# Where small helper steps stand in the first stage of a four-layer expert and recurrent kernel

### What does this kernel compute?

```python
# layer 0, condition: two shared experts, eight routed ones of which each token takes two
h = silu(x @ s_w1[e].T) * (x @ s_w3[e].T);  shared += h @ s_w2[e].T          # e = 0, 1 (256 wide each)
s = sigmoid(concat(x, t) @ W_router.T);     gates = top 2 of s + bias, shares of s
h = gelu(x @ r_w1[e].T);                    routed += (h @ r_w2[e].T) * gates[:, e]   # e = 0..7, 128 wide
c = (shared / 2 + routed) / 4
# layer 0, ffn: each expert chooses 8 of the 32 tokens of every sequence
probs = softmax(c @ gate_w);  top_p, top_idx = top_k(probs over tokens, 8)
y = gelu(c[top_idx] @ w1[e]) @ w2[e] * top_p;   x = x + scatter_add(y)
```

### What does the change do?

Seven edits, all in the order of steps in the first stage:

- The low part of `rw2` (number 4) is made in two halves of 512 columns, one behind the low part of unit 4, one behind that of unit 5.
- `turn_gates` of the second router part moves from behind expert 5 to behind expert 4 of the loop, on TensorE; on ScalarE `x_high(2, 0)` moves from behind the store of these gates and unit 14's high part to in front of both.
- `x_low(2, 0)` on GpSimd moves from behind unit 16 to behind unit 13.
- In `chunk`, `x_low` of the next chunk moves from behind unit 3 to behind unit 6.
- The store of chunk 0's scores moves from the end of VectorE's first two chunks to behind the first unit of chunk 2.
- The gather copies are shared out: ScalarE copies `xin_high`, VectorE `xin_low` (semaphore `s_gxl`); the copies stand behind units 9, 10, 11 and behind the last one, and the four gather products behind units 7, 8, 9 and 10 instead of 7, 9, 10 and behind the last.
- The splits of experts 0 and 1 on VectorE move from behind units 10 and 11 to behind the last unit.

```diff
--- before.py
+++ after.py
@@ -469,7 +469,7 @@
-            CHOICE_CHUNK, LAST_GATHER = 5, (7, 9, 10)
+            CHOICE_CHUNK, LAST_GATHER = 5, (7, 8, 9, 10)
             def chunk(c, par, last=False):
                 n = len(UNITS)
@@ -521,16 +521,15 @@
                         store_turned(acc_bank[par][0:64, 0:P], 2)
                     if c == CHOICE_CHUNK and u == 0:
                         choice_exp(0)
-                    if last and u == 10:
-                        gather_copy(0)
+                    if last and u >= 9:
+                        gather_copy(u - 9, (0,), act, s_gx)
                 if last:
                     hidden_high(c, n - 1, units[n - 1])
-                    gather_copy(1)
-                    gather_copy(2)
+                    gather_copy(3, (0,), act, s_gx)
                 for u in range(n):
                     hidden_low(c, u)
-                    if u == 3 and not last:
+                    if u == 6 and not last:
                         x_low(c + 1, 1 - par)
                 for u, (kind, j) in enumerate(units):
@@ -543,6 +542,8 @@
                         routed_gated(c, par, j, u)
                     if u == 6:
                         chunk_store_tokens(c - 1, 1 - par)
+                    if c == 2 and u == 0:
+                        chunk_store_scores(0, 0)
                     if u == 9:
                         chunk_store_scores(c - 1, 1 - par)
                     if c == CHOICE_CHUNK - 1 and u == 10:
@@ -555,14 +556,18 @@
                         tokens_high(dve, 0, u // 4)
                     if last and u in (5, 8):
                         tokens_low(0, u // 6)
-                    if last and u >= 10:
-                        expert_split(u - 10)
+                    if last and u >= 9:
+                        gather_copy(u - 9, (1,), dve, s_gxl)
                     if c == CHOICE_CHUNK and u >= 9:
                         choice_tables(0, acc_bank[1 - par][:, P:2 * P], (u - 9,))
                     if c == CHOICE_CHUNK + 1 and u == 1:
                         choice_tables(0, None, (3,))
                     if c == CHOICE_CHUNK + 1 and u == 4:
                         choice_rows(0)
+                if last:
+                    expert_split(0)
+                    gather_copy(3, (1,), dve, s_gxl)
+                    expert_split(1)
                 if not last:
                     load_gate_rows(c + 1, 1 - par)
                 if c == 2:
@@ -610,11 +615,14 @@
                     act.wait_ge(s_sw2, 1)
                 act.copy(hl[0][:, :], w[:, :]).then_inc(s_whi, 1)
-            def split_moe_low(k):
+            def split_moe_low(k, half=None):
                 hl, w = MOE[k]
                 pool.wait_ge(s_wmoe[k], 16)
                 pool.wait_ge(s_whi, k + 1)
-                pool.tensor_tensor(hl[1][:, :], w[:, :], hl[0][:, :].bitcast(F32), ALU.subtract).then_inc(s_split, 1)
+                cols = slice(None) if half is None else slice(half * CHUNK, (half + 1) * CHUNK)
+                ins = pool.tensor_tensor(hl[1][:, cols], w[:, cols], hl[0][:, cols].bitcast(F32), ALU.subtract)
+                if half != 0:
+                    ins.then_inc(s_split, 1)
             def logits(lo, hi):
                 for i in range(lo, hi):
@@ -733,7 +741,7 @@
                     first_second(V_RO0 + j)
                     if j + 2 < NRO:
                         gate_columns(j + 2)
-                    if j == 5:
+                    if j == 4:
                         turn_gates(r_bank[1], PART1[0], PART1[1], PART1[4])
                 for j in range(NRO):
                     if j + LEAD_B < NRO:
@@ -808,9 +816,9 @@
                 for j in range(NRO):
                     first_gelu(j)
                     if j == NRO - 1:
+                        x_high(2, 0)
                         store_turned(r_bank[1][:, 0:P], 1)
                     first_high(V_RO0 + j - 1)
-                x_high(2, 0)
                 for j in range(NRO):
                     routed_gelu(1, j)
                     first_high(V_RO1 + j - 1)
@@ -986,8 +994,6 @@
                         chunk_store_tokens(0, 0)
                     if j == 6:
                         route_gates(PART2)
-                    if j == 7:
-                        chunk_store_scores(0, 0)
             def first_low(v):
                 pool.wait_ge(s_hi, v + 1)
@@ -1004,10 +1010,11 @@
                 x_low(1, 1)
                 first_low(2)
                 first_low(3)
-                split_moe_low(4)
                 for v in range(4, 2 * NUNITS):
                     first_low(v)
-                    if v == V_RO1:
+                    if v in (4, 5):
+                        split_moe_low(4, v - 4)
+                    if v == V_RO1 - 3:
                         x_low(2, 0)
             def first_chunks_sp():
@@ -1119,7 +1126,7 @@
             LEAD = 3
             U2 = 2 * E
             s_ld, s_oh, s_cs, s_ga2, s_gx = [sem("s_ld0"), sem("s_ld1")], sem("s_oh"), sem("s_cs"), sem("s_ga2"), sem("s_gx")
-            s_res, s_es = sem("s_res"), sem("s_es")
+            s_res, s_es, s_gxl = sem("s_res"), sem("s_es"), sem("s_gxl")
             s_h, s_hg, s_y2, s_y, s_ye, s_yt, s_yl, s_st, s_so = (sem(n) for n in (
                 "s_h", "s_hg", "s_y2", "s_y", "s_ye", "s_yt", "s_yl", "s_st", "s_so"))
             onehot0 = [in_x1(f"onehot0{par}", 2048 + par * 1024, 1024, F32R)[:, :] for par in range(2)]
@@ -1183,6 +1190,7 @@
                 pe.wait_ge(s_cs, 2 * (q // 2) + 2)
                 if q:
                     pe.wait_ge(s_gx, q)
+                    pe.wait_ge(s_gxl, min(q, 4))
                 for i in range(2):
                     tile = 2 * b + i
                     slots = slice(tile * SLOT_TILE, (tile + 1) * SLOT_TILE)
@@ -1191,15 +1199,17 @@
                                        chosen(g, par)[:, slots], start=True, stop=True)
                 mm.then_inc(s_ga2, 1)
-            def gather_copy(q):
+            def gather_copy(q, parts, eng, done):
+
                 g, par, b = q // 4, (q // 2) % 2, q % 2
-                act.wait_ge(s_ga2, q + 1)
+                eng.wait_ge(s_ga2, q + 1)
                 at = (par * HALF_TILES + 2 * b) * SLOT_E
-                for k in range(2):
+                cast = eng.copy if eng is act else eng.tensor_copy
+                for k in parts:
                     dst = xin(g, k).rearrange("p (e s) -> p e s", e=E)[:, :, at:at + 2 * SLOT_E]
-                    cp = act.copy(dst.rearrange("p e (i s) -> p e i s", i=2),
-                                  gather_banks(q)[k][:, :].rearrange("p (i e s) -> p e i s", i=2, e=E))
-                cp.then_inc(s_gx, 1)
+                    cp = cast(dst.rearrange("p e (i s) -> p e i s", i=2),
+                              gather_banks(q)[k][:, :].rearrange("p (i e s) -> p e i s", i=2, e=E))
+                cp.then_inc(done, 1)
             def expert_split(k):
                 e = k % E
@@ -1217,6 +1227,8 @@
                     pe.wait_ge(s_es, 2 * (g * E + e + 1))
                 if w % U2 == 0:
                     pe.wait_ge(s_gx, 4 * (g + 1))
+                if w == 0:
+                    pe.wait_ge(s_gxl, 4)
                 if w >= 4:
                     pe.wait_ge(s_hg, w - 3)
                 x_parts = [xin(g, k)[:, e * SLOT_GE:(e + 1) * SLOT_GE] for k in range(2)]
@@ -1245,9 +1257,7 @@
             for c in range(2, NCHUNK - 1):
                 chunk(c, c % 2)
             chunk(NCHUNK - 1, 1, last=True)
-            gather_product(3)
             chunk_evacuate(NCHUNK - 1, 1)
-            gather_copy(3)
             chunk_transposes(NCHUNK - 1, 1)
             chunk_scores(NCHUNK - 1, 1, last=True)
             chunk_store_scores(NCHUNK - 1, 1, last=True)
@@ -1396,7 +1406,7 @@
                     if g and u == 3:
                         slots_out(g - 1, 1)
                     if g < GROUPS - 1 and u - LEAD in GATHER_AFTER:
-                        gather_copy(4 * (g + 1) + GATHER_AFTER[u - LEAD])
+                        gather_copy(4 * (g + 1) + GATHER_AFTER[u - LEAD], (0, 1), act, s_gx)
                 if g == 0:
                     act.wait_ge(s_sum, MEANS)
                 slots_out(g, 0)
```

### Where does the old version spend its time?

The page is one execution under the profiler, slowest core; times in us unless marked ns, Lnnn a source line. Parts: engine busy times, 40 slices in busy tenths (PEclk is TensorE's granted clock), DMA queues, the critical chain, the costliest instruction groups (busy, mean ns, idle before and its releaser), DMA issues.

```text
span 579.8 us, 10309 instructions
## 1 busy us (share of the span) xinstructions
PE 557.6 (96%) x3501; PEld 480.4 (83%) x3501; DVE 438.1 (76%) x1034; ACT 367.4 (63%) x786; POOL 206.5 (36%) x198
## 2 busy tenths in 40 slices
PE   9998999998999899999999979999999999999996
PEld 7765777876877799999999867899888888888785
DVE  5966655555668779576746449989999999999966
ACT  4456667768766675454543234777777777778874
POOL 5756678787788401978000000110000000000200
PEclk9999999999999999999999999999999999999999
DMA  8634305403072212021000000000000000000001
GB/s 294 181 127 151 145 1 219 182 19 128 1 247 86 90 38 79 1 90 39 2 1 1 0 1 2 2 1 2 1 10 10 11 10 10 11 11 11 9 20 47
DMA packets 13212, 33.19 MB, mean 57 GB/s; under 512 B 3068, under 2 KB 6632, under 8 KB 12264
## 3 DMA queue, kind: packets, MB, share of 16 engines
q1 hardware_dynamic: 13160, 32.52, 15.6%
HBM read 30.24 MB, written 2.28 MB: 56 GB/s over the span
## 4 chain that ended last, share of the span: by engine, by line
PE 78%; POOL 8%; ACT 6%; DVE 5%; issue 3%; DVEq 0%; ACTq 0%
PE bank L1236 9%; PE bank L345 9%; PE bank L347 8%; PE bank L346 8%; PE bank L1606 5%; PE bank L1598 4%; PE bank L1630 4%; PE bank L1698 4%; POOL hidden_low L397 3%; PE bank L1631 3%; PE bank L1305 3%; POOL hidden_low L994 2%; PE bank L1190 1%; POOL x_low L340 1%; PE bank L1590 1%
## 5 line engine op out<-in xcount | busy, mean ns | idle before, releaser
L397 POOL TENSOR_TENSOR hidden_low<-hidden,hidden_high 128x512 fp32r<-128x512 f32 x72 | 93.8, 1315 | 30.9 <-ACT hidden_high L392 30.2
L1986 POOL CAST h_high<-h 128x256 fp32r<-128x256 f32 x15 | 7.3, 486 | 211.0 <-ACT h L1791 211.0
L462 ACT ACTIVATE bank<-bank 128x512 f32<-128x512 f32 x56 | 32.7, 583 | 33.9 <-PE bank L347 33.7
L466 DVE TENSOR_TENSOR hidden<-bank,big 128x512 f32<-128x512 f32 x56 | 38.5, 687 | 16.9 <-ACT bank L462 16.1
L392 ACT CAST hidden_high<-hidden 128x512 fp32r<-128x512 f32 x73 | 44.9, 615 | 6.3 <-DVE hidden L458 3.9
L1630 PE MATMUL bank<-taps_high,q1T 128*128 128x512 f32 x94 | 45.4, 483 | 0.2
L345 PE MATMUL bank<-xin_high,sw_high 128*128 128x256 f32 x128 | 43.8, 342 | 0.1
L1631 PE MATMUL bank<-taps_low,q1T 128*128 128x512 f32 x94 | 37.0, 394 | 0.0
L994 POOL TENSOR_TENSOR hidden_low<-hidden,hidden_high 128x512 fp32r<-128x512 f32 x24 | 30.7, 1285 | 15.5 <-ACT hidden_high L772 15.3
L346 PE MATMUL bank<-xin_low,sw_high 128*128 128x256 f32 x128 | 36.1, 282 | 0.0
L347 PE MATMUL bank<-xin_high,sw_low 128*128 128x256 f32 x128 | 35.9, 280 | 0.0
(11 more groups left out here) (277 smaller groups left out, 1796.3 us busy)
## 6 DMA issues: line engine op xcount, KB each, us to landing
big<-gates_scratch SPq DMA_DIRECT2D x7, 2048.0 KB, 7.6
w<-in_f_w SPq DMA_DIRECT2D x16, 256.0 KB, 5.7
onehot<-topi_scratch SPq DMA_DIRECT2D x8, 512.0 KB, 3.8
outT<-x SPq DMA_DIRECT2D x15, 128.0 KB, 1.8
xT<-in_xT SPq DMA_DIRECT2D x3, 512.0 KB, 7.6
hidden<-in_ffn_w SPq DMA_DIRECT2D x3, 256.0 KB, 5.3
hidden<-in_conv_w SPq DMA_DIRECT2D x3, 256.0 KB, 4.4
xT<-in_xT SPq DMA_DIRECT2D x2, 256.0 KB, 4.1
```

The lines of the kernel that those rows point to most:

```text
L397: pool.tensor_tensor(hidden_hl[u % 3][1][:, :], hidden[u % 3][:, :], hidden_hl[u % 3][0][:, :].bitcast(F32), ALU.subtract).then_inc(s_lo, 1)
L466: dve.tensor_tensor(hidden[u % 3][:, :].rearrange("p (i k) -> p i k", k=P), r_bank[j % 2][:, :].rearrange("p (i k) -> p i k", k=P), gate_r ...
```

### How long did it take before?

| | before |
|---|---|
| median of 3 runs | 581.07 us (580.97 to 581.84) |
| the profiled execution | 581.14 us, span 579.8 us |
| TensorE busy | 557.6 us, 96% of the span |
| VectorE, ScalarE, GpSimd busy | 438.1, 367.4, 206.5 us |
| chain that ended last | TensorE 78%, GpSimd 8%, ScalarE 6%, VectorE 5%, issue 3% |
| granted TensorE clock | full speed in all 40 slices of the span |

### What was predicted before the run?

TensorE was taken to bound the kernel, so only its waits in the first stage counted: 5.3 us gained less 2.0 lost in the last chunk gives 3.3, 581.14 to 577.8 us. The range was 575.6 to 580.2.

### Did it help?

The kernel needs nearly the same time, 0.47% less.

| | before | after |
|---|---|---|
| median of 6 runs | 581.23 us (580.97 to 581.84) | 578.81 us (577.97 to 579.03) |
| ratio, 95% interval | | 0.9953 (0.9941 to 0.9966) |
| the profiled execution, its span | 581.14, 579.8 us | 579.03, 577.7 us |
| TensorE busy | 557.6 us | 557.5 us |
| experts' first matmul | 200.30 us | 196.39 us |

The kernel is 2.4 us faster; 3.3 were forecast. The experts start 3.9 us earlier, but the span is only 2.1 us shorter: 1.8 us are lost behind the stage that was changed.

A forecast was written before the change was run, and what follows sets the result against it.

The forecast's parts named there:

- Term 1: First part, rw2's low part in halves: the wait before unit 4 goes, a smaller one comes at low 6; 0.7 us gained.
- Term 2: Turned gates earlier and chunk 2's token halves moved: unit 14's second product and what follows come earlier; 1.4 us gained.
- Term 3: Chunk 0's score store behind chunk 2's first unit: the wait before unit 0 at 70.60 goes; 0.99 us gained.
- Term 4: x_low behind unit 6, chunks 2 to 6: wait before unit 4 goes, 0.47 in four chunks, 0.3 in chunk 6; 2.2 gained.
- Term 5: Last chunk, gather copies and expert splits: ScalarE waits for gather product 0, delaying units 9 to 11; 2.0 us lost.
- the split beside low 11: Last chunk: VectorE's expert split running beside unit 11's low half on GpSimd costs 0.1 us.
- the last rival: Chunk 2: another wait stands behind the moved scores, so the move does nothing; 578.8 us, chance 0.08.

The follow-up runs named there:

- without edit 5: The change with the last chunk's gather copies, gather products and expert splits left as before: 575.55 us, ratio 0.9894.
- edit 5 alone: The kernel before with only the change's last-chunk part (gather copies, gather products, expert splits): 586.68 us, ratio 1.0072.

### Why was the prediction right, and where it failed?

- **Bound and place.** TensorE's waits set the time: with one edit alone, what it had gained behind its own place was still there at the experts and at the end, to 0.1 or less.
- **Term 1**, 0.7: 0.73 in after, 0.78 alone. The wait moved to low 6, as worked out; it is 0.98 there (0.82 and 0.16 for the start spacing), where 1.2 was forecast.
- **Term 2**, 1.4: 1.37, and 1.36 alone. The wait before unit 14, forecast at 0.6, is 0.45 (0.29 and 0.16 for the start spacing).
- **Term 3**, 1.0: 1.00, and 1.09 alone.
- **Term 4**, 2.2: 2.4 and 2.31. Only chunk 6 was mis-sized: 0.3 was taken, and 0.47 came. Low 7 is ready in time, but nothing is left of the 0.2 to spare that was worked out: it ends 0.05 ahead of unit 7's product in each chunk, as near as at a product that waits. In the kernel without edit 5 unit 7 of chunk 6 did wait.
- **Term 5**, -2.0: -2.0 (5.92 at unit 7, 3.91 at the experts). ScalarE's 2.98 at the first copy is there as drawn, and so are the second products of units 9 and 10 (194.97 and 196.83 with edit 5 alone, 195.0 and 196.9 worked out). TensorE's three waits are there, but the second, before unit 10, is 0.43 and not 0.8 or more, and a fourth, before the transposes, was not drawn. That the sum comes out at 2.0 is in part luck: low 11 ended about 0.3 later than worked out (193.38 + 5.92 = 199.3 for 199.0), and the experts began 3.0 behind it instead of 3.3. Before, a wait of 0.48 ahead of gather product 3 (198.33) stood in that stretch, which the list of waits in the prediction leaves out.
- **Inside term 5, the split beside low 11** was mis-sized: 0.1 was taken, 1.69 - 1.28 = 0.4 measured, and unit 11's product starts right behind it. VectorE's split started 0.13 ahead of low 11 and kept its 0.69; GpSimd paid. The Trainium skill (SBUF — State Buffer, "Who interferes with whom") lets the second to issue wait for the rest of the first, here 0.56; the trace agrees with its direction and lies below it. The 0.1 was read off a row in which VectorE came second: `sw_low` at 195.72 began with 1.10 of a low half still to run, and VectorE paid 0.97 of it. Behind the change VectorE came first, and GpSimd paid 0.41 of 0.56. At `ctok_low` VectorE paid 0.76 of 0.89 and 0.47 of 0.60, at `topf` without edit 5 1.14 of 1.29: each time all of the rest but 0.13 to 0.15.
- **The step that failed** is the last one: the granted clock "is at full speed over the whole span, so no term comes from it", and behind 200.30 the stages "depend on it alone, so all of it reaches the end". The clock row of before said nothing on a kernel with waits that before did not have. I had forecast three waits close together, and did not ask what TensorE's clock does after them. It fell for 3.41 us and cost 1.51 us. With all waits or the last two filled it stayed up there, with the first two filled it fell, in the profiled executions. The Trainium skill (TensorE: Matmul & The Clock Gate, "A second HAM failure mode: psum-queue depth-cycling") tells of a kernel in which frequent short idle times between groups of matmuls let the clock swing between its levels, and in which throughput was lost by it. The trace agrees in that no wait is long, the longest of the four being 1.20; it shows one fall, not a swing to and fro.

The account of the profiled execution: 3.3 forecast, 0.2 more from terms 1 to 4, 0.4 from the earlier start, 1.5 lost to the clock and 0.3 to the wait at 274.97 give 2.1; 581.14 - 2.1 = 579.0. So it is in part luck that the median is only 1.0 above the forecast: a loss of 1.8 that was not foreseen stands against 0.6 that was not foreseen either. The median is also the time of the last rival, 578.8, but not by its mechanism: term 3 gave its whole 1.0. What sets how far into `taps_low` the operation `ctok_low` begins is open; no run was made for it.

### What carries over to other kernels?

A copy that waits for another engine, put in front of the work that feeds the bound engine, made that engine wait in each round here; the same copy behind that work was nearly free. Waits on TensorE that stand close together can cost more than their sum: here its clock fell behind them in the profiled executions. Where a forecast has new ones, add a term for it, and read the granted clock of the stretch behind. Where an operation of VectorE meets one of GpSimd, each with two operands in SBUF (the on-chip memory), look which begins first: here the second one was longer by most of the rest of the first. Gains are best read as markers along the trace, since edits of 0.1% drown in the scatter of the runs, but the marker of the last edit is not the end of the kernel.

### What did the hardware show that was not expected?

- TensorE fell to 1.2 GHz in a kernel in which it is busy 96% of the span: for 3.41 us in after, 6.83 us with edit 5 alone, each time behind the same four waits of 0.4 to 1.2 us. With the first two filled it fell behind the last two alone, 1.14 and 0.68.
- Between executions of one kernel it varies whether this happens: 582.4 to 582.8 us without, 586.3 to 587.7 with it, for edit 5 alone.
- With the waits filled (all four, or the last two) the clock fell near the end of the kernel, from about 572 us on, at a cost of 0.6 and 0.3 us; in before it fell there too, 0.04 us ahead of the end.
- VectorE and GpSimd took turns where each had two operands from SBUF: the one that began second was longer by the rest of the first less 0.13 to 0.15 us, at low 11, `sw_low`, `ctok_low` and `topf`.
